# A fused perceiver block in Bass: other PSUM banks for the last tile, small work moved from GpSimd to VectorE, and a new hand-written order on every engine

## The chip, the cores and the metric

The kernel runs on one core of a Trainium2 chip. Times are microseconds (us) of the device for one execution of the whole kernel. The engines are TensorE (PE), VectorE (DVE), ScalarE (ACT) and GpSimd (POOL); SyncE (SP) issues the loads and stores. They run side by side, each takes its own instructions strictly in the order in which they are written, and they wait for each other by semaphores.

## What is computed

Three residual layers on x of 32 x 32 rows of 256 numbers (1024 rows in all):

```python
x = x + xattn(layernorm(x), ctx)      # 16 heads of 16, 257 context rows of 192 for each of the 32 batches
x = x + attn(layernorm(x))            # retention: q k' * decay @ v, group norm, silu gate, plus a gelu branch
x = x + ffn(layernorm(x))             # gelu(x W1' + b1) W2' + b2, W1 and W2 ternary

# xattn
scores = einsum('bhid,bhjd->bhij', q, k) * scale
out = softmax(where(mask, scores, -max)) @ v @ Wo
# attn, on x_ = rmsnorm(x) * rms_w
q, k, v, ff = split(x_ @ w_qkvff.T, [C, 2*C, 3*C])
y = ((xpos(q) @ xpos(k).T) * decay) @ v
y = silu(x @ w_gated.T + b) * (groupnorm(y) * gn_w + gn_b) @ w_proj.T + b_proj
out = x + gelu(ff) @ w_ff.T + y
```

## The kernel before

The 1024 rows are T = 8 tiles (u or t = 0 to 7) of 128 rows, and a tile holds four batches b. For each batch the cross attention has its stages: context_transposed and keys and values (products with the context, each split in an f16 high and low part), scores for four groups of heads g, exps on ACT, probs_transposed (the f32 probabilities, turned on PE), attend. These are written stage(t, b) or stage(t, b, g). After attention a tile goes through stages written stage(u): OT and WO (output projection, result x1), TR (transpose of the normed x), QK, GA, VR and FFN (products for q and k, gate, v and the gelu branch), T2 (transpose of the rotated q and k), ST (scores of the retention), Y (times v), ACCff, YT and ACC (output of the layer, x2), T3 (transpose of the normed x2), Ha and Hb (hidden units of the FFN, half each), O2 (its output). A stage's name stands on several engines: Ha is 16 matmuls on PE, four gelus on ACT and the high part on DVE, and low_a on POOL gives its low part.

**Order.** No scheduler sets it. Each engine has a function step(t) with a list of run(stage, ...) calls, and a table moved that says "play these items right behind that item". In step t the attention of tile t runs, and between its items the stages of tiles t-1, t-2 and t-3. run_steps or a loop plays all steps. So PE's matmuls of several tiles are interleaved, until behind step 7 only the stages of tiles 6 and 7 are left: the tail.

**Banks.** PSUM has eight banks of 512 f32 columns. Attention has p_ct, p_kv, p_s0, p_s1, p_pt and p_o, one tile each; all stages of a whole tile share the two halves of p_r, called r0 and r1. A stage that writes r0 must wait until the last reader of r0 is done, which is what waits like `need(pe, sem("x2_ready"), u)` in TR or `need(pe, sem("h_g_ready"), 8 * u - 4)` in T2 stand for.

**Names used below.** wkv_lo is the low part of the key and value weights (wkv_low, L1153), last_t and v_last belong to the 257th context row (last_taken, last_values), and last_products is a dozen matmuls for it. SP waits for v_last before it goes on with the loads of vl, xq and the weights. ternary is four operations on DVE that round W1 and W2. gate_out computes gate (L1303). r_queries (L1702) spreads the four heads' queries into rbd for ST, v_blocks (L1685) spreads v into vbd for Y; rbd and vbd lie in w2_n, so the profile calls both w_n. low_hidden (L1649) is low_a and low_b; its tiles lie in w1_t and are called w_t. qk_sum is L1679, qk and qk_t lie in scratch. xu is the rms-normed x (L1257).

## Time and profile before

| | us |
|---|---|
| three runs | 391.93, 390.83, 392.45 |
| median | 391.93 |
| the profiled execution | 390.62 |
| its span, first to last instruction | 388.6 |

Busy time in the profiled span of 388.6 us:

| engine | busy us | share |
|---|---|---|
| PE (matmul) | 337.3 | 87% |
| PE (weight load) | 269.9 | 69% |
| DVE | 290.6 | 75% |
| ACT | 250.7 | 65% |
| POOL | 246.6 | 63% |

The mean clock granted to PE is 0.939 of 2.4 GHz. In the profile the ends of matmuls are modelled, and a matmul starts before the one ahead of it is over, so the distance of two starts says what one costs. A share of busy time is an average over stretches that differ: at the start the engines wait for loads and for each other, in the middle PE is nearly full, and in the tail all run one behind the other.

### The profile page before, as it was taken

How to read it: one execution, taken by the hardware profiler on the slowest of the kernel's cores; microseconds unless marked ns; L12 is line 12 of the kernel's file. 1: busy time of each engine (PE TensorE's matmuls, PEld its weight loads, DVE VectorE, ACT ScalarE, POOL GpSimd, SP SyncE). 2: the span in 40 equal slices, each digit the busy share in tenths (PEclk: the TensorE clock that was granted, in tenths of full speed). 3: DMA queues.
4: the chain of work that ended last, by engine and by line, in shares of the span. 5: the costliest groups of instructions: out<-in, count | busy, mean ns of one | idle time of the engine just before them, and what ended most of it. 6: DMA issues, size and time to landing. Idle time of an engine off the chain costs nothing.

```text
span 388.6 us, 11726 instructions
## 1 busy us (share of the span) xinstructions
PE 337.3 (87%) x4148; PEld 269.9 (69%) x4148; DVE 290.6 (75%) x854; ACT 250.7 (65%) x634; POOL 246.6 (63%) x398
## 2 busy tenths in 40 slices
PE   0868778999999999999999999999999997776646
PEld 0546466787787878887888787878887776544434
DVE  1236888999899699979997999799979978442331
ACT  3148874896977976797779767976787475014002
POOL 2342469545978598659866976796678528635612
PEclk9999968999999999999999999999999999579656
DMA  6189654111210211121112111211100000000000
GB/s 196 51 258 277 128 98 117 30 29 44 69 29 29 57 30 30 42 57 30 29 43 57 30 30 42 56 30 29 42 24 18 13 3 17 0 0 2 13 2 13
DMA packets 33336, 20.31 MB, mean 52 GB/s; under 512 B 12704, under 2 KB 32384, under 8 KB 33280
## 3 DMA queue, kind: packets, MB, share of 16 engines
q1 hardware_dynamic: 32832, 19.18, 18.8%
q8 instruction: 34, 0.56, 0.6%
q10 hardware_dynamic: 448, 0.39, 0.3%
q14 instruction: 22, 0.18, 0.2%
HBM read 18.47 MB, written 1.10 MB: 50 GB/s over the span
## 4 chain that ended last, share of the span: by engine, by line
PE 58%; DVE 16%; issue 10%; ACT 7%; POOL 6%; SPq 1%; DMA 1%; DVEq 0%; POOLq 0%; ACTq 0%
PE p_pt L484 6%; PE p_r L689 3%; PE p_r L512 3%; PE p_s L469 3%; ACT w_n L961 2%; PE p_ct L429 2%; PE p_r L700 2%; PE p_r L530 2%; DVE sm L1176 2%; PE p_r L569 2%; DVE v_s L1153 2%; DVE p_lo L1153 2%; PE p_kv L441 2%; PE p_r L570 2%; POOL y_rstd L1712 2%
## 5 line engine op out<-in xcount | busy, mean ns | idle before, releaser
L925 ACT ACTIVATE prob_raw<-sm,neg_max 128x257 f32<-128x257 f32 x128 | 64.2, 504 | 5.7 <-DVE neg_max L1176 5.5
L1176 DVE CUSTOM_DVE_ANT_0 sm<-p_s,mask_b 128x257 f32<-128x257 f32 x128 | 50.3, 418 | 10.4 <-PE p_s L471 9.3
L1153 DVE SCALAR_TENSOR_TENSOR p_lo<-p_pt,p_hi 128x512 f16<-128x512 f32 x64 | 43.6, 682 | 6.4 <-ACT p_hi L891 6.2
L891 ACT ACTIVATE p_hi<-p_pt 128x512 f16<-128x512 f32 x64 | 38.0, 594 | 15.8 <-PE p_pt L484 15.8
L484 PE MATMUL p_pt<-ident,prob_raw 128*128 128x128 f32 x256 | 41.0, 283 | 5.3 <-DVE p_lo L1153 3.5
L484 PEld LDWEIGHTS p_pt<-ident,prob_raw 128*128 128x128 f32 x256 | 28.0, 142 | 13.5 <-ACT prob_raw L925 7.2
L1583 POOL TENSOR_TENSOR c<-ctx_s,c 128x384 f16<-128x384 f32 x32 | 30.6, 956 | 5.6 <-ACT c L891 5.5
L501 PE MATMUL p_o<-v_s,p_hi 128*128 128x64 f16 x256 | 29.4, 194 | 1.0 <-DVE p_lo L1153 0.9
L1198 DVE COPY o_raw<-p_o 32x64 f32<-32x64 f32 x128 | 27.3, 213 | 3.7 <-PE p_o L503 0.7
L502 PE MATMUL p_o<-v_s,p_hi 128*128 128x64 f16 x256 | 29.4, 194 | 0.0
L503 PE MATMUL p_o<-v_s,p_lo 128*128 128x64 f16 x256 | 29.4, 194 | 0.0
L1649 POOL TENSOR_TENSOR w_t<-w_n,w_t 128x512 f16<-128x512 f32 x16 | 18.6, 1168 | 14.4 <-DVE w_t L1265 14.4
L891 ACT ACTIVATE c_t<-p_ct 128x768 f16<-128x768 f16 x32 | 25.8, 806 | 3.1 <-PE p_ct L429 3.1
L891 ACT ACTIVATE k_hi<-p_kv 128x512 f16<-128x512 f32 x32 | 19.1, 596 | 11.6 <-PE p_kv L445 11.4
L1153 DVE SCALAR_TENSOR_TENSOR k_lo<-p_kv,k_hi 128x512 f16<-128x512 f32 x32 | 22.0, 688 | 4.7 <-ACT k_hi L891 4.7
L501 PEld LDWEIGHTS p_o<-v_s,p_hi 128*128 128x128 f16 x256 | 23.8, 98 | 2.4 <-issue 2.3
L1611 POOL TENSOR_TENSOR o_sum<-o_raw,last_pv 128x128 f32<-128x128 f32 x16 | 7.3, 454 | 28.6 <-DVE rsum L1192 19.5
L925 ACT ACTIVATION_READ_ACCUMULATOR prob_raw<-sm,neg_max 128x1 f32 x128 | 24.7, 193 | 0.0
L1712 POOL TENSOR_TENSOR y_rstd<-y_ve,halves 128x16 f32<-128x16 f32 x8 | 23.3, 2917 | 0.7
L891 ACT ACTIVATE v_s<-p_kv 128x512 f16<-128x512 f32 x32 | 19.0, 595 | 7.2 <-PE p_kv L457 7.2
L1153 DVE SCALAR_TENSOR_TENSOR v_s<-p_kv,v_s 128x512 f16<-128x512 f32 x32 | 21.9, 683 | 2.4 <-ACT v_s L891 2.3
L502 PEld LDWEIGHTS p_o<-v_s,p_hi 128*128 128x128 f16 x256 | 23.2, 98 | 0.5
(220 smaller groups left out, 1228.2 us busy)
## 6 DMA issues: line engine op xcount, KB each, us to landing
ctx_s<-in_ctx SPq DMA_DIRECT2D x32, 192.0 KB, 3.2
mask_b<-mask_dram SPq DMA_DIRECT2D x32, 64.2 KB, 3.1
w_n<-in_w SPq DMA_DIRECT2D x2, 1024.0 KB, 10.2
qkvff_n<-in_qkvff SPq DMA_DIRECT2D x1, 1280.0 KB, 6.7
xq<-in_x SPq DMA_DIRECT2D x8, 128.0 KB, 3.2
xr<-in_x SPq DMA_DIRECT2D x8, 128.0 KB, 3.0
out<-qkvff_n SPq DMA_DIRECT2D x8, 128.0 KB, 2.4
vl<-vl_dram SPq DMA_DIRECT2D x4, 224.0 KB, 5.3
```

What stands on the lines that cost most here:

```text
L484: last = nc.tensor.transpose(p_pt[:, at:at + P], prob[:, par, 2 * pair + i, P * j:P * j + P], ident[:, :])
L501: mm(o, p_hi[:, pair, 2 * i + j, :], v_s[:, b, j, g, 0, :], start=(j == 0), stop=False)
L502: mm(o, p_hi[:, pair, 2 * i + j, :], v_s[:, b, j, g, 1, :], start=False, stop=False)
L503: last = mm(o, p_lo[:, pair, 2 * i + j, :], v_s[:, b, j, g, 0, :], start=False, stop=(j == 1))
L891: return nc.scalar.activation(o, i, ACT.Copy, scale=scale)
L925: nc.scalar.activation(prob[:, par, g, :], sm[:, g, :], ACT.Exp, bias=neg_max[:, g:g + 1], scale=-1.0, accum_out=sums[:, b, g:g + 1]).then ...
L1153: return v.scalar_tensor_tensor(out=o, in0=x, scalar=scale, in1=high, op0=ALU.mult, op1=ALU.subtract)
L1176: v.tensor_tensor_reduce(sm[:, g, :], p_s[half][:, 0:M], mask_b[:, b, :], -(HD ** -0.5), HUGE, ALU.add, ALU.min, neg_max[:, g:g + 1]).then ...
L1198: v.tensor_copy(o_raw[rows, par, :, :], own).then_inc(sem("o_taken"), 1)
L1583: g_.tensor_tensor(c_16[:, par, :, CC:], ctx_s[:, b, :, :], c_16[:, par, :, 0:CC], ALU.subtract).then_inc(sem("lo_done"), 1)
L1649: g_.tensor_tensor(h_lo[:, part, :], h_g[:, part, :], h_hi[:, part, :], ALU.subtract).then_inc(sem("h_lo_ready"), 1)
L1712: g_.tensor_tensor(y_rstd[:, :], y_ve[:, :], halves[:, 0, :], ALU.pow).then_inc(sem("y_rstd_ready"), 1)
```

## The change

1. **Banks of the last tile.** A function bank(u, stage) gives r0 and r1 as before for tiles 0 to 6, and for tile 7 a bank of attention. The waits that guarded the shared bank fall away for tile 7, and for T3, Ha, Hb and O2 of tile 6 too. FFN and VR wait for x_hi and x_lo themselves.
2. **From POOL to DVE, for tile 7 alone.** r_queries(7) becomes last_r_queries, low_a(7) and low_b(7) become last_low_hidden, the same operations on the same operands.
3. **Order.** The lists step(t) and the tables moved are new on all four engines. The start changes (wkv_low, ident_half, last_taken, the first context_transposed, constants and mask_values), each step does, and so does the end. SP's program is unchanged.

```diff
+        SHARED = {"OT": r1, "WO": r1, "TR": r0, "QK": r1, "GA": r0, "FFN": r0, "VR": r1, "T2": r1, "Y": r0, "ACC": r0,
+                  "YT": r1, "T3": r1, "Ha": r1, "Hb": r0, "O2": r1, "ST0": r0, "ST1": r1}
+        LAST = {"OT": p_kv, "WO": p_kv, "TR": p_ct, "QK": p_pt, "GA": p_s[0], "FFN": p_o, "VR": p_s[1], "T2": p_kv,
+                "Y": p_ct, "ACC": p_pt, "YT": p_kv, "T3": p_s[0], "Ha": p_o, "Hb": p_ct, "O2": p_s[1],
+                "ST0": p_s[0], "ST1": p_s[1]}
+
+        def bank(u, stage):
+            return (LAST if u + 1 == T else SHARED)[stage]
...
             def TR(u):
                 pe.wait_ge(sem("xn_ready"), u + 1)
                 pe.wait_ge(sem("xu_ready"), u + 1)
-                need(pe, sem("x2_ready"), u)
+                if u + 1 < T:
+                    need(pe, sem("x2_ready"), u)
+                o = bank(u, "TR")
...
             def ST(u):
-                apart(pe, (sem("rbd_ready"), u + 1), (sem("ff_g_ready"), u + 1), (sem("h_g_ready"), 8 * u),
-                      (sem("y_ready"), u))
+                if u + 1 < T:
+                    apart(pe, (sem("rbd_ready"), u + 1), (sem("ff_g_ready"), u + 1), (sem("h_g_ready"), 8 * u),
+                          (sem("y_ready"), u))
+                else:
+                    apart(pe, (sem("rbd_last_ready"), 1), (sem("gate_b_ready"), u + 1), (sem("vr_ready"), u + 1))
...
+            def last_r_queries():
+                dve.wait_ge(sem("qk_t_ready"), T)
+                dve.wait_ge(sem("st_done"), T - 1)
+                for m in range(2):
+                    last = v.tensor_tensor(
+                        rbd[:, m, :, :, :],
+                        qk_t[:, m, :].rearrange("p (b r) -> p b r", b=TB).unsqueeze(2).broadcast_to([P, TB, A, S]),
+                        head_mask[:, :].unsqueeze(1).unsqueeze(3).broadcast_to([P, TB, A, S]), ALU.mult)
+                last.then_inc(sem("rbd_last_ready"), 1)
+
+            def last_low_hidden(half):
+                part = slice(4 * half, 4 * half + 4)
+                dve.wait_ge(sem("h_hi_ready"), 2 * T - 1 + half)
+                v.tensor_tensor(h_lo[:, part, :], h_g[:, part, :], h_hi[:, part, :], ALU.subtract
+                                ).then_inc(sem("h_lo_last_ready"), 1)
...
+                (Y, 7): [(FFN, 7), (ACCff, 7)],
...
             def step(t):
                 run(scores, t, 0, 0)
                 run(scores, t, 0, 1)
...
-                run(values, t, 1)
+                run(context_transposed, t, 2)
                 run(scores, t, 1, 0)
                 run(scores, t, 1, 1)
                 run(ST, t - 2)
-                run(context_transposed, t, 2)
+                run(values, t, 1)
                 run(attend, t - 1, 3, 1)
```

In the tail PE's order of stages was TR 7, QK 7, GA 7, T3 6, FFN 7, VR 7, Ha 6, Hb 6, T2 7, O2 6, ST 7, Y 7, ACCff 7, YT 7, and is now TR 7, T3 6, Ha 6, QK 7, GA 7, Hb 6, T2 7, VR 7, O2 6, ST 7, Y 7, FFN 7, ACCff 7, YT 7. Ahead of it, Y 6, OT 7, WO 7, YT 6, ACCff 6, ACC 6 became Y 6 (four attention items earlier), OT 7, YT 6, WO 7, ACCff 6, ACC 6.

The start, on DVE. Before (a row is number, line, operation, output<-inputs; ident is ident16, q_mv and xnq belong to q_norm, low parts are SCALAR_TENSOR_TENSOR):

```order
1 L1429 CAST ident<-ident 128x128
2 L1153 SCALAR_TENSOR_TENSOR wkv_lo<-prob_raw,wkv_hi 128x1536
3 L1433 COPY last_t<-p_r 128x32
4 L1434 COPY last_t<-p_r 64x32
5 L1203 BN_STATS q_stats<-xq 128x6
6 L1205 BN_AGGR q_mv<-q_stats 128x2
7 L1214 TENSOR_SCALAR xnq<-xq,q_mv,q_rstd 128x256
8 L1444 TENSOR_SCALAR v_last<-p_r 32x64 x4
9 L1220 TENSOR_TENSOR q_lo<-p_r,q_hi 128x256
10 L1451 TENSOR_TENSOR kl_lo<-p_r,kl_hi 128x64
```

and now:

```order
1 L1261 BN_STATS q_stats<-xq 128x6
2 L1263 BN_AGGR q_mv<-q_stats 128x2
3 L1508 COPY last_t<-p_r 128x32
4 L1509 COPY last_t<-p_r 64x32
5 L1272 TENSOR_SCALAR xnq<-xq,q_mv,q_rstd 128x256
6 L1519 TENSOR_SCALAR v_last<-p_r 32x64 x4
7 L1504 CAST ident<-ident 128x128
8 L1526 TENSOR_TENSOR kl_lo<-p_r,kl_hi 128x64
9 L1211 SCALAR_TENSOR_TENSOR wkv_lo<-prob_raw,wkv_hi 128x1536
10 L1278 TENSOR_TENSOR q_lo<-p_r,q_hi 128x256
```

The two copies of last_t and the statistics moved ahead; wkv_lo moved from the first place behind v_last, just ahead of q_lo.

One turn between two steady steps on DVE; the same rows repeat in every step. Rows up to `k_lo` of the next tile's second batch; w_t is the high part of the hidden units (Ha, Hb), scratch is qk_t of T2, v_s the low part of values. Before:

```order
512 L1153 SCALAR_TENSOR_TENSOR v_s<-p_kv,v_s 128x8x64
513 L1265 CAST w_t<-w_n 128x512 x2
514 L1283 COPY scratch<-p_r 128x512
515 L1153 SCALAR_TENSOR_TENSOR p_lo<-p_pt,p_hi 128x512
516 L1198 COPY o_raw<-p_o 32x64 x4
...
521 L1153 SCALAR_TENSOR_TENSOR k_lo<-p_kv,k_hi 128x2x256
522 L1203 BN_STATS q_stats<-xq 128x6
524 L1310 TENSOR_TENSOR qkvff_n<-p_r,qkvff_n 128x256
525 L1303 SCALAR_TENSOR_TENSOR gate<-gate_th,gate_b 128x256
```

and now:

```order
510 L1211 SCALAR_TENSOR_TENSOR p_lo<-p_pt,p_hi 128x512
511 L1362 SCALAR_TENSOR_TENSOR gate<-gate_th,gate_b 128x256
512 L1323 CAST w_t<-w_n 128x512
513 L1211 SCALAR_TENSOR_TENSOR v_s<-p_kv,v_s 128x8x64
...
518 L1341 COPY scratch<-p_r 128x512
519 L1323 CAST w_t<-w_n 128x512
520 L1261 BN_STATS q_stats<-xq 128x6
522 L1211 SCALAR_TENSOR_TENSOR p_lo<-p_pt,p_hi 128x512
523 L1256 COPY o_raw<-p_o 32x64 x4
...
528 L1211 SCALAR_TENSOR_TENSOR k_lo<-p_kv,k_hi 128x2x256
```

The gate operation moved from behind k_lo to the head of this row, and the two high parts no longer stand side by side.

The tail on DVE, from the last products of QK(7) to ST(7). Before:

```order
711 L1297 TENSOR_TENSOR scratch<-p_r,sin_t 128x256
712 L1288 SCALAR_TENSOR_TENSOR gate_b<-p_r,b_gate 128x256
713 L1240 TENSOR_TENSOR f_lo<-p_r,f_hi 128x256
714 L1265 CAST w_t<-w_n 128x512 x2
715 L1283 COPY scratch<-p_r 128x512
716 L1310 TENSOR_TENSOR qkvff_n<-p_r,qkvff_n 128x256
717 L1303 SCALAR_TENSOR_TENSOR gate<-gate_th,gate_b 128x256
718 L1316 TENSOR_TENSOR st<-p_r,decay 128x256 x2
```

and now:

```order
718 L1356 TENSOR_TENSOR scratch<-p_pt,sin_t 128x256
719 L1323 CAST w_t<-w_n 128x512
720 L1346 SCALAR_TENSOR_TENSOR gate_b<-p_s,b_gate 128x256
721 L1323 CAST w_t<-w_n 128x512
722 L1341 COPY scratch<-p_kv 128x512
723 L1436 TENSOR_TENSOR w_n<-scratch,head_mask 128x512 x2
724 L1369 TENSOR_TENSOR qkvff_n<-p_r,qkvff_n 128x256
725 L1375 TENSOR_TENSOR st<-p_s,decay 128x256 x2
```

Each high part w_t stands by itself, T2's copy is followed by the two operations of last_r_queries (w_n), and gate is gone from here (it now follows y_ss of tile 7).

## Rows read from the trace of the kernel before

**Rows 1.** Busy time of each engine by stretch; the first line names the columns.
```profile
core 0: us, PE busy (x) PEld busy (x) DVE busy (x) ACT busy (x) POOL busy (x), PEclk, DMA share, GB/s
0.00:24.00 24.00, 11.33 (x57) 7.86 (x58) 6.02 (x16) 6.96 (x12) 9.23 (x21) 1.00 0.48 130
24.00:62.00 38.00, 27.91 (x250) 20.64 (x248) 27.30 (x74) 27.48 (x70) 18.00 (x24) 0.90 0.76 192
215.50:253.70 38.20, 37.55 (x511) 31.12 (x508) 34.11 (x103) 29.77 (x77) 28.93 (x50) 1.00 0.16 40
348.97:350.34 1.37, 1.37 (x26) 1.35 (x25) 0.42 (x1) 0.69 (x2) 1.37 (x2) 1.00 0.00 0
361.90:385.80 23.90, 15.53 (x110) 11.24 (x110) 5.84 (x14) 3.09 (x10) 7.91 (x9) 0.50 0.00 1
```

**Rows 2.** Order of time on DVE at the start: start, duration, line, operation.
```profile
8.40 1.80 DVE L1153 SCALAR_TENSOR_TENSOR wkv_lo<-prob_raw,wkv_hi 128x1536 f16<-128x1536 f32 x1 [5.18 <-ACT wkv_hi L891]
10.12 0.18 DVE L1433 COPY last_t<-p_r 128x32 f32<-128x32 f32 x1
...
15.94 0.60 DVE L1444 TENSOR_SCALAR v_last<-p_r 32x64 f32<-32x64 f32 x4 [2.98 <-PE p_r L775]
```

**Rows 3.** Order of time on PE at the start; in brackets idle time and releaser.
```profile
16.99 2.07 PE L561 MATMUL p_r<-xq_t,wq 128*128 128x128 f32 x8 [0.47 <-ACT xq_t L891]
...
22.42 0.27 PE L469 MATMUL p_s<-k_hi,qbd_hi 64*128 64x257 f16 x1 [1.47 <-POOL qbd_lo L1629]
...
56.03 0.27 PE L441 MATMUL p_kv<-c_t,wkv_hi 128*128 128x256 f16 x1 [1.63 <-DVE v_s L1153]
```

**Rows 4.** Order of time on PE, turn of a steady step, values(t,1).
```profile
253.96 0.28 PE L453 MATMUL p_kv<-wkv_hi,c_t 128*128 128x256 f16 x1 [0.19 <-DVE k_lo L1153]
```

**Rows 5.** Order of time on DVE, turn to step 7 and tail.
```profile
292.24 1.86 DVE L1303 SCALAR_TENSOR_TENSOR gate<-gate_th,gate_b 128x256 f32<-128x256 f32 x1
...
326.39 0.44 DVE L1303 SCALAR_TENSOR_TENSOR gate<-gate_th,gate_b 128x256 f32<-128x256 f32 x1
...
338.60 0.35 DVE L1257 TENSOR_SCALAR xu<-xn,rnrm 128x256 f32<-128x256 f32 x1
```

**Rows 6.** Order of time on POOL: start, turn to step 7, tail.
```profile
8.70 2.26 POOL L1583 TENSOR_TENSOR c<-ctx_s,c 128x384 f16<-128x384 f32 x1
...
11.90 0.91 POOL L1583 TENSOR_TENSOR c<-ctx_s,c 128x384 f16<-128x384 f32 x1
...
291.93 1.89 POOL L1685 TENSOR_TENSOR w_n<-vr,batch_mask 128x1024 f32<-128x1024 f32 x1
...
348.68 1.28 POOL L1679 TENSOR_TENSOR scratch<-scratch 128x512 f32<-128x512 f32 x1 [3.18 <-DVE scratch L1297]
...
355.06 1.15 POOL L1649 TENSOR_TENSOR w_t<-w_n,w_t 128x512 f16<-128x512 f32 x1 [4.41 <-DVE w_t L1265]
...
357.69 2.04 POOL L1702 TENSOR_TENSOR w_n<-scratch,head_mask 128x512 f32<-128x512 f32 x2
359.69 2.07 POOL L1685 TENSOR_TENSOR w_n<-vr,batch_mask 128x1024 f32<-128x1024 f32 x1
```

**Rows 7.** Order of time on PE: ACCff in a steady step, then the tail.
```profile
229.35 1.99 PE L689 MATMUL p_r<-wff,ff_g 128*128 128x256 f32 x8
...
330.78 0.82 PE L512 MATMUL p_r<-ident,o_c 128*64 128x64 f32 x16 [1.39 <-POOL o_c L1615]
...
342.51 0.41 PE L594 MATMUL p_r<-ident,xn 128*128 128x128 f32 x2 [0.61 <-DVE x L1363]
...
354.67 0.63 PE L657 MATMUL p_r<-ident,scratch 128*128 128x128 f32 x4
...
361.91 1.08 PE L679 MATMUL p_r<-w_n,st 128*32 128x64 f32 x32 [1.42 <-POOL w_n L1685]
364.19 3.78 PE L689 MATMUL p_r<-wff,ff_g 128*128 128x256 f32 x8 [1.20 <-DVE y_ctr L1329]
368.84 1.12 PE L512 MATMUL p_r<-ident,y_n 128*64 128x64 f32 x16 [0.87 <-DVE y_n L1340]
```

More of the change, by code:

```diff
@@ L58, with runner @@
 SLOTS = 5
-def runner(moved, started):
-    away = {item for items in moved.values() for item in items} | set(started)
+def runner(moved, elsewhere):
+    away = {item for items in moved.values() for item in items} | set(elsewhere)
     def play(item):
@@ L521, in OT @@
                     pe.wait_ge(sem("job_lo"), 13)
-                last = heads_transposed(r1, [o_c[:, b, :] for b in range(TB)])
+                last = heads_transposed(bank(u, "OT"), [o_c[:, b, :] for b in range(TB)])
                 last.then_inc(sem("ot_done"), 1)
@@ L688, in ACCff @@
                 for e in range(4):
-                    mm(r0[:, 0:C], ff_g[:, e, :], wff[:, e, :], start=(e == 0), stop=False)
+                    mm(bank(u, "ACC")[:, 0:C], ff_g[:, e, :], wff[:, e, :], start=(e == 0), stop=False)
             def YT(u):
-                more = u + 1 < T
+                more = u + 2 < T
                 apart(pe, (sem("y_n_ready"), u + 1), (sem("x1_ready"), u + 2 if more else 0))
-                heads_transposed(r1, [y_n[:, b, :, :] for b in range(TB)]).then_inc(sem("yt_done"), 1)
+                heads_transposed(bank(u, "YT"), [y_n[:, b, :, :] for b in range(TB)]).then_inc(sem("yt_done"), 1)
             def ACC(u):
@@ L699, in ACC @@
                 for h in range(2):
-                    last = mm(r0[:, 0:C], y_t[:, h, :, :], wproj[:, h, :], start=False, stop=(h == 1))
+                    last = mm(bank(u, "ACC")[:, 0:C], y_t[:, h, :, :], wproj[:, h, :], start=False, stop=(h == 1))
                 last.then_inc(sem("acc_done"), 1)
@@ new lines, in _ @@
+                (XT, 0): [(context_transposed, 0, 0)],
+                (Q, 0): [(context_transposed, 0, 1)],
+                (keys, 0, 0): [(scores, 0, 0, 0)],
+                (values, 0, 0): [(context_transposed, 0, 2)],
+                (scores, 0, 0, 1): [(scores, 0, 0, 2)],
+                (scores, 0, 1, 0): [(probs_transposed, 0, 0, 0)],
+                (scores, 0, 1, 3): [(values, 0, 1), (weights, 0, 'qkvff', 0), (weights, 1, 'qkvff', 1)],
+                (context_transposed, 0, 3): [(probs_transposed, 0, 0, 1), (weights, 2, 'qkvff', 2)],
@@ new lines, in _ @@
+                (keys, 1, 3): [(weights, 13, 'proj', 0)],
+                (scores, 1, 3, 1): [(GA, 0)],
+                (attend, 1, 2, 0): [(FFN, 0)],
+                (context_transposed, 2, 2): [(ST, 0)],
+                (keys, 6, 3): [(context_transposed, 7, 0)],
+                (ACC, 4): [(context_transposed, 7, 1)],
+                (attend, 6, 2, 0): [(scores, 7, 0, 0)],
+                (attend, 6, 2, 1): [(scores, 7, 0, 1)],
+                (attend, 6, 3, 0): [(scores, 7, 0, 2), (scores, 7, 0, 3), (ST, 5), (attend, 6, 3, 1),
+                                    (keys, 7, 1), (Y, 5), (probs_transposed, 7, 0, 0)],
@@ new lines, in _ @@
+                (context_transposed, 7, 2): [(OT, 6), (values, 7, 1), (WO, 6), (attend, 7, 0, 0)],
+                (scores, 7, 1, 1): [(probs_transposed, 7, 0, 1), (keys, 7, 2), (YT, 5), (ACCff, 5), (ACC, 5)],
+                (scores, 7, 1, 3): [(probs_transposed, 7, 1, 0), (TR, 6)],
+                (values, 7, 2): [(QK, 6), (GA, 6)],
+                (scores, 7, 2, 1): [(keys, 7, 3), (T3, 5), (FFN, 6), (VR, 6)],
+                (scores, 7, 2, 3): [(Ha, 5)],
+                (probs_transposed, 7, 1, 1): [(Hb, 5), (T2, 6)],
@@ L854, in step @@
                 run(probs_transposed, t, 1, 0)
+                run(Q, t + 1)
                 run(attend, t, 0, 1)
+                run(scores, t, 2, 2)
+                run(scores, t, 2, 3)
+                run(keys, t, 3)
                 run(YT, t - 2)
@@ L1087, in _ @@
+                (squares_sum, 7): [(T3, 6)],
+                (Hb, 6): [(VR, 7), (GA, 7)],
+                (y_squares, 7): [(FFN, 7)],
             }
@@ L1764, in _ @@
             }
-            run = runner(moved, [(context_low, 0, 0)])
+            run = runner(moved, [(r_queries, 7), (low_a, 7), (low_b, 7)])
             def step(t):
                 run(last_key, t, 1)
-                run(v_blocks, t - 2)
-                run(queries, t, 3)
+                run(context_low, t, 2)
+                run(output_scaled, t - 1, 1)
+                run(low_a, t - 3)
+                run(low_b, t - 3)
+                run(r_queries, t - 2)
                 run(q_norm, t + 1)
+                run(gates, t - 2)
+                run(context_low, t, 3)
@@ L1789, in step @@
+                run(out_bias, t - 2)
                 run(queries, t + 1, 1)
                 run(queries, t + 1, 2)
-                run(last_value, t, 2)
-                run(output_scaled, t, 1)
-                run(qk_sum, t - 1)
-                run(out_bias, t - 2)
-                run(context_low, t + 1, 2)
-                run(low_a, t - 2)
-                run(low_b, t - 2)
-                run(r_queries, t - 1)
-            for t in range(-1, T + 2):
+                run(v_blocks, t - 1)
@@ L1801, in _ @@
+            for t in range(-1, T + 3):
                 step(t)
```

500 lines of the change are left out of this document (263 added, 237 removed).

## The prediction, written before the changed kernel was run

> **What bounds the kernel now.** I read the busy time by stretch first [rows 1]. The profiled execution took 390.62 us, its span 388.6, and 2.0 us lie outside the span; the change touches none of these. The span falls into four parts. The start, 0 to 24 us: PE is busy 11.33. The first step, 24 to 62: PE 27.91 of 38.00, so some 10 us in which PE waits. The steady steps (the row from 215.50 stands for five alike): PE 37.55 of 38.20, so PE's own work is the step, and DVE with 34.11 is close behind. Last, from 330.80, where attention is over: 58 us in which no engine is full. The chain of waits there runs through every engine in turn, and in its last 24 us the clock granted to PE is 0.50 of full (1.2 GHz), where it was 1.00 at 349, behind a run of matmuls.
>
> So three different questions decide: how early the first attention item gets going and how well step 0 fills PE; whether the steady step can lose its 0.65 us of idle PE, or gets a new wait; and how much of the tail's chain goes.
>
> **Start.** In the chain at the start DVE spends 1.80 us on wkv_lo before it copies last_t at 10.12 [rows 2]; last_products (L772 to L775) needs that copy, and v_last follows at 15.94, when these matmuls are over. The changed order puts the statistics of xq (0.41) and last_t ahead, and wkv_lo behind v_last. Nothing else holds last_t: last_n and xq are loaded ahead of the mask, and POOL was done with the mask at 8.70 [rows 6]. So last_t can be there near 8.3 instead of 10.3, and v_last, which these matmuls released at 15.94, at about 12.8. That is 3.1 us earlier, as the first context transposes, which stood ahead of last_products on PE, now come behind as well. SP's queue, which waits for v_last before it loads vl, xq and the weights, moves by the same 3.1. But wkv_lo now stands between v_last and the first keys: v_last 0.60, two small copies (about 0.4), then 1.80, which gives 12.8 + 2.8 = 15.6. On PE the query projection (2.07, L561 [rows 3]) and two context transposes stand between, to about 17.2. The first keys followed the projection directly, at 16.99 + 2.07 less their overlap, 18.9. So 1.7 us are left of the 3.1; the queries on POOL, which released the first scores at 22.42 [rows 3], hang on the same projection and move along. I take 1.8.
>
> In step 0 PE waits for v_s, which stands on DVE behind long ternary operations (1.63 us before 56.03 is the largest [rows 3]). The new order puts p_lo and masks between the four ternary operations and brings more of tile 0's attention ahead of them. The sum of DVE and ACT work in this step is unchanged, 27.30 and 27.48 of 38.00 us [rows 1], so there is room. Bounds: nothing back, or half of the 10 us. I take 2.2, a little more than the one wait that the order plainly addresses, because other single-buffered loops (p_kv, p_pt) keep their latencies. Start and first step together: **-4.0** (bounds -1.5 and -7).
>
> **Steady steps.** Every engine's order changes here too. On PE, values(t,1) now stands behind ST and not ahead of it. That takes away the wait of PE for k_lo (0.19 before 253.96 [rows 4]) and gives DVE 1.1 us more for st ahead of Y, where the rest of the 0.65 lies. Against it stands DVE's queue: k_lo(t,1) is the last of a row of a dozen operations there, and gate_out now comes ahead of the row. A gate operation of 0.44 us (326.39) took 1.86 us at 292.24 [rows 5], while POOL ran v_blocks from 291.93 to 293.82 [rows 6]: it ended when POOL's operation did. In the new order POOL's v_blocks again falls beside gate_out, so the 1.4 us of stretch stay in DVE's row, and I find DVE some 0 to 1 us late for keys(t,1) and values(t,1). The gain cannot pass 0.65 a step; a loss of 0.4 a step is as easy. I take 0.3 for five steps: **-1.5** (bounds +2 and -3.3). In the last attention step PE's list of stages is the same, Y(6) included, and the order now ends with two turns of the one bank p_pt (transpose, ACT copy, DVE low part) with less of PE's work between them, since O2(5) and ST(6) moved ahead. Some 1.3 us are lost there, and about as much won from waits ahead: **0** (bounds +1.5 and -1.5).
>
> **The tail**, counted from OT(7), which starts at 330.78 [rows 7]. Each number in brackets is the same event before, from the rows.
> - y_n(6) is ready by then, so YT(6) follows OT(7) at once, WO(7) at 1.8, ACCff(6) and ACC(6) from 3.8. At 1.2 GHz the eight matmuls of ACCff take 3.78 (at 2.4 they took 1.99) [rows 7], ACC's four about 1.5, so ACC(6) is done at 9.0 and x2 at 9.5.
> - TR(7) waited for x2 (0.61 us of idle, at 342.51), because it used x2's bank. With its own bank it waits for xu, and in the new DVE order rms_norm(7) stands behind ACC(6) and its statistics: xu at 10.9 where it was 8.2 (338.60 + 0.35 [rows 5]). So TR(7) starts at 11.0 [11.7]: the freed bank gives only 0.7.
> - T3(6) and Ha(6) now come ahead of QK(7): QK(7) ends at about 17 and POOL's sum qk starts at 18.7, where it was 17.9 (348.68 [rows 6]). Nothing is won so far.
> - T2(7) stood behind FFN, VR, Ha and Hb and the bank r1, at 354.67 [23.9], though POOL's sum qk was ready at 348.68 + 1.28 [19.2]. Now it follows the sum (1.28) directly: 20.0. **This is the freed bank that counts, 3.9 us.**
> - The spread of the queries took POOL 2.04, behind two h_lo of 1.15 each, and ended at 359.73 [29.0]; v_blocks followed with 2.07 [rows 6], and released Y. On DVE two operations with 128x512 outputs: the nearest rows are gate's 0.44 for 128x256 on DVE [rows 5], which doubled less the fixed part is some 0.7, and POOL's own 1.02. I take 0.70 each. T2 with its copy takes 1.4: 20.0 + 1.4 + 1.4 = 22.8.
> - POOL meanwhile has low_a, low_b and v_blocks: 20.0 + 1.15 + 1.15 + 2.07 = 24.4. DVE's spread reads two tensors of SBUF, as gate_out does, and POOL's operations beside it read SBUF. By rows 5 and 6 one of them waits for the other: the spread ends at 24 to 25, or v_blocks does at 25. ST and st (0.75 each) and Y follow: Y(7) at about 25.8 [31.1]. **-5.3.**
> - FFN(7), which was done early, now stands on PE between Y(7) and ACCff(7): 24 matmuls, which took 1.3 us at 348.97 at a granted clock of 1.00 [rows 1], so 2.7 at 0.50, and a gelu of about 0.6 ahead of ACCff's 1.99 or 3.78. Behind Y's 1.08 that is 5.1 to 8.4 us after Y's start; YT(7) began 6.93 after it (361.91 to 368.84), released by y_n. So 0 or +1.5, and I take +0.8.
> - h_lo of the last tile on DVE: about 0.65 in place of 1.15, and only the first half is on the path: -0.5. The small rest (the other banks of T3, Ha, Hb, O2) had no wait.
>
> Tail: -5.3 + 0.8 - 0.5 = **-5.0** (bounds -3 and -8.5).
>
> **The rule that weighs against the move to DVE.** POOL's own operation of 0.91 us (c, at 11.90) took 2.26 at 8.70, beside DVE's wkv_lo from 8.40 to 10.20 [rows 2, 6]: it ended 0.76 after DVE's. The Trainium skill, SBUF — State Buffer, section "SBUF: two separate sides", says that a VectorE operation with two SBUF inputs and a GpSimd operation that reads SBUF exclude each other for the whole instruction, whichever starts first. The trace agrees, in both directions. Without this exclusion the spread would end at 22.8, Y(7) would start at 24.4 and the tail would come to -6.4.
>
> **Sum.** -4.0 - 1.5 + 0 - 5.0 = -10.5, so 380.1 for an execution like the profiled one. The median of the three runs is 1.3 above it: 391.9 - 10.5 = **381.4 us**.
>
> **Rivals.**
> - *PE keeps 2.4 GHz and DVE and POOL interleave well.* Ha(6), QK, GA and Hb(6) are now dense in front of T2, so the clock may be up earlier and stay up through Y, FFN and ACCff. QK and GA at full clock give 1.5 us, Y, ACCff and the missing +0.8 give 1.5, the steady step gives its whole 0.65: 391.9 - 4.0 - 3.3 - 8.0 = 376.6. For it: the clock was 1.00 in FFN, behind QK and GA [rows 1]. Against: it was back at 0.50 from 361.9 [rows 1], behind 1.2 us and more of idle PE at T2, ST and Y, and the new pauses around TR and T3 are as long. Chance 0.2.
> - *DVE and POOL exclude each other at each place where they meet.* Spread and v_blocks run in turn (ends of both near 26), the steady steps gain nothing, step 0 keeps its waits behind ternary: -1.8 + 0 - 3 = -4.8, 387. For it: rows 5 and 6. Against: both engines meet as often before the change. Chance 0.22.
> - *The end on the other side: DVE's row in the steady step becomes the bound.* If every SBUF operation of POOL in that row (v_blocks, key copies, context_low) holds DVE, k_lo(t,1) and v_lo(t,1) come late for keys(t,2) by 2 us and more in each of six steps, and PE, in order, stands. It decides from 10.5 / 6 = 1.75 us a step; at 2.5 the time is 391.9 + 4.5 = 396. DVE's 34.11 of 38.20 is the reason to name it; that the stretches are in the 34.11 already speaks against it. Chance 0.05.
> - *The banks were not what the tail waited for,* and the head is held by loads: only the DVE spread helps, about 1 us. That T2 ran 4.7 us after its data was ready speaks against it. About 391. Chance 0.03.
>
> **How the numbers follow.** Forecast 0.5 (378.5 to 385), rivals as above. A measurement can tell some 0.5%, 2 us, from no change. Faster by more: 0.5 + 0.2 + 0.22 = 0.92; same 0.04; slower 0.04 (the case at 396, less the part of it that stays near 0). The range 376 to 388 leaves out about a fifth: the ends of the first two rivals and the last two.
>
> **What would show it.** The first scores near 20.6 instead of 22.42. A steady step of 37.6 to 38.2, with PE's waits ahead of keys and values. TR(7) 11 us after OT(7) and released by xu, T2(7) at 20, Y(7) near 26; the two spread operations on DVE longer than 0.7, or v_blocks longer than 2.07; FFN(7)'s gelu as the releaser of ACCff(7). It is wrong if step 0 is no shorter, if a steady step is over 38.6, or if the clock in the tail differs much.

## The result and the profile after

The changed kernel takes 387.1 us (median of 20 runs, 384.24 to 389.94), the kernel before, in as many runs, 390.81 (386.64 to 392.95). The ratio is 0.9936, 95% interval [0.9909, 0.9963]. The prediction was 381.4 us. So the direction came out, and the size did not: 2.5 to 3.7 us were won, by ratio and by medians, where 10.5 were forecast. The ratio and its interval are of fast executions alone, none more than 1.5% above the fastest of its kernel, and the medians are of all. The time lies inside the stated range of 376 to 388, near its upper end.

The profiled execution took 387.10 us, its span is 385.3 (390.62 and 388.6 before). Busy time by stretch, in the columns of [rows 1]; the third row is one steady step, the last a stretch of the tail:

```profile
core 0: us, PE busy (x) PEld busy (x) DVE busy (x) ACT busy (x) POOL busy (x), PEclk, DMA share, GB/s
0.00:24.00 24.00, 13.33 (x75) 9.27 (x76) 7.35 (x20) 8.87 (x15) 10.86 (x24) 1.00 0.54 156
24.00:62.00 38.00, 29.10 (x226) 21.39 (x225) 25.48 (x71) 22.98 (x62) 14.59 (x21) 0.74 0.73 175
211.10:248.70 37.60, 37.43 (x510) 30.95 (x508) 33.26 (x103) 29.38 (x77) 28.96 (x49) 1.00 0.16 41
345.00:385.00 40.00, 24.43 (x242) 18.00 (x242) 18.54 (x32) 8.37 (x23) 13.39 (x13) 0.77 0.02 8
```

A steady step is now 37.60 us long with 0.17 of idle PE, where 38.20 held 0.65 [rows 1]. In the first step PE's clock is 0.74 where it was 0.90. To see where the time went, each landmark on PE is read as lost time: its start, less the sum of what all matmuls ahead of it cost, each at its usual distance to the next one at full clock (taken from the two traces between 100 and 320 us; where a kind is not found there, its short distances elsewhere). That takes out that the two orders have different stages ahead of the same landmark. Worked out from the two traces, the lost time within each stretch, in us:

```
stretch (from one landmark to the next)        before   after   difference   predicted
start to the first scores of tile 0             15.0    12.65      -2.35       -1.8
to the first scores of tile 1 (first step)      18.2    23.4       +5.2        -2.2
to the first scores of tile 6 (five steps)      10.5     9.0       -1.5        -1.5 (steady)
to WO(7) (step 6 and last attention)            11.5    12.5       +1.0         0
WO(7) to the last matmul                        33.2    27.05      -6.1        -5.0
```

The first step is what failed; the rest sums to -9, near the -8.3 that the prediction has for it. These are differences of two single executions, and part of the tail's 6.1 is the clock of just these two (see the tail, in the part on why the prediction was wrong).

**Start.** DVE and then PE:

```profile
7.96 0.16 DVE L1508 COPY last_t<-p_r 128x32 f32<-128x32 f32 x1
...
12.67 0.60 DVE L1519 TENSOR_SCALAR v_last<-p_r 32x64 f32<-32x64 f32 x4 [1.45 <-PE p_r L805]
...
13.70 1.75 DVE L1211 SCALAR_TENSOR_TENSOR wkv_lo<-prob_raw,wkv_hi 128x1536 f16<-128x1536 f32 x1
```

```profile
20.40 0.27 PE L479 MATMUL p_s<-k_hi,qbd_hi 64*128 64x257 f16 x1 [1.47 <-POOL qbd_lo L1713]
...
34.56 0.63 PE L494 MATMUL p_pt<-ident,prob_raw 128*128 128x128 f32 x4 [1.69 <-DVE p_lo L1211]
...
47.82 0.19 PE L511 MATMUL p_o<-v_s,p_hi 128*128 128x64 f16 x1 [1.37 <-DVE p_lo L1211]
...
51.88 0.56 PE L759 MATMUL p_r<-abs_sum,ones 128*128 128x2 f32 x2 [1.69 <-ACT scratch L1090]
```

last_t is there at 8.0 and v_last at 12.67 (15.94 before, [rows 2]); wkv_lo follows it, 13.70 to 15.45, and the first scores start at 20.40 in place of 22.42 [rows 3]. The other three rows are PE's longest waits in the first step: for p_lo (1.69 and 1.37), and for the sums of weights on ACT (1.69). The wait of 1.63 for v_s [rows 3] went. Waits for p_lo were there before too, at another place, and the longest of the step was one of them:

```profile
60.83 0.63 PE L484 MATMUL p_pt<-ident,prob_raw 128*128 128x128 f32 x4 [1.86 <-DVE p_lo L1153]
```

**Tail**, on PE, DVE and POOL. The landmark OT(7) is at 333.38 (330.78 before, [rows 7]).

```profile
333.38 1.12 PE L522 MATMUL p_kv<-ident,o_c 128*64 128x64 f32 x16 [2.32 <-POOL o_c L1699]
...
342.90 0.41 PE L607 MATMUL p_ct<-ident,xn 128*128 128x128 f32 x2 [1.91 <-DVE xu L1315]
...
352.33 0.66 PE L680 MATMUL p_kv<-ident,scratch 128*128 128x128 f32 x4 [1.21 <-POOL scratch L1763]
...
357.81 0.70 PE L694 MATMUL p_s<-w_n,scratch 64*32 64x128 f32 x32 [1.80 <-DVE w_n L1436]
359.46 0.82 PE L705 MATMUL p_ct<-w_n,st 128*32 128x64 f32 x32 [0.95 <-DVE st L1375]
...
363.65 1.99 PE L719 MATMUL p_pt<-wff,ff_g 128*128 128x256 f32 x8 [0.69 <-ACT ff_g L1038]
366.64 0.69 PE L522 MATMUL p_kv<-ident,y_n 128*64 128x64 f32 x16 [1.00 <-DVE y_n L1399]
```

```profile
350.74 0.42 DVE L1323 CAST w_t<-w_n 128x512 f16<-128x512 f32 x1
...
352.33 1.34 DVE L1323 CAST w_t<-w_n 128x512 f16<-128x512 f32 x1 [0.84 <-ACT w_n L1003]
353.60 0.68 DVE L1341 COPY scratch<-p_kv 128x512 f32<-128x512 f32 x1
354.31 3.45 DVE L1436 TENSOR_TENSOR w_n<-scratch,head_mask 128x512 f32<-128x512 f32 x2
```

```profile
350.91 1.37 POOL L1763 TENSOR_TENSOR scratch<-scratch 128x512 f32<-128x512 f32 x1 [7.04 <-DVE scratch L1356]
352.24 1.15 POOL L1733 TENSOR_TENSOR w_t<-w_n,w_t 128x512 f16<-128x512 f32 x1
353.76 1.16 POOL L1733 TENSOR_TENSOR w_t<-w_n,w_t 128x512 f16<-128x512 f32 x1 [0.36 <-DVE w_t L1323]
354.87 2.34 POOL L1769 TENSOR_TENSOR w_n<-vr,batch_mask 128x1024 f32<-128x1024 f32 x1
```

TR(7) starts 9.5 us behind OT(7) and waits for xu (11.0 predicted, 11.7 before), POOL's sum at 17.5 (18.7, 17.9), T2(7) at 18.95 (20.0, 23.9), Y(7) at 26.1 (25.8, 31.1). ACCff(7) is released by the gelu of FFN(7), as forecast. The two operations of the spread on DVE took 3.45 us together (1.15 and 2.38 one by one, overlapping a little), not 1.4.

### The profile page after: what moved, and what is told of

It reads as the page before. It is cut to its first block, busy times and chain, and to the rows that moved or that the text cites. A ratio compares the mean times of both kernels' runs of the same rounds, so it can differ in the third digit from the quotient of the medians.

```text
span 385.3 us, 11734 instructions
## 1 busy us (share of the span) xinstructions
PE 337.5 (88%) x4148; PEld 270.1 (70%) x4148; DVE 293.5 (76%) x858; ACT 249.2 (65%) x634; POOL 241.3 (63%) x394
## 4 chain that ended last, share of the span: by engine, by line
PE 66%; DVE 9%; issue 9%; POOL 8%; ACT 5%; SPq 1%; DMA 1%; DVEq 0%; POOLq 0%; ACTq 0%
PE p_pt L494 6%; PE p_r L719 4%; PE p_s L479 3%; POOL w_t L1733 3%; PE p_r L572 2%; PE p_r L522 2%; PE p_ct L439 2%; PE p_kv L463 2%; PE p_kv L451 2%; PE p_r L541 2%; PE p_o L511 2%; PE p_r L730 2%; PE p_kv L467 2%; PE p_kv L466 2%; PE p_kv L464 2%
## 5 line engine op out<-in xcount | busy, mean ns | idle before, releaser
L1211 DVE SCALAR_TENSOR_TENSOR p_lo<-p_pt,p_hi 128x512 f16<-128x512 f32 x64 | 43.7, 683 | 16.2 <-ACT p_hi L933 15.7
L494 PEld LDWEIGHTS p_pt<-ident,prob_raw 128*128 128x128 f32 x256 | 29.0, 144 | 11.1 <-issue 7.6
L479 PE MATMUL p_s<-k_hi,qbd_hi 64*128 64x257 f16 x128 | 20.6, 284 | 4.1 <-POOL qbd_lo L1713 1.5
L513 PEld LDWEIGHTS p_o<-v_s,p_lo 128*128 128x128 f16 x256 | 23.3, 99 | 0.0
L1685 POOL TENSOR_TENSOR last_pv<-vl,prob_raw 128x64 f32<-128x64 f32 x32 | 9.8, 306 | 20.9 <-ACT prob_raw L967 20.8
```

Source lines behind the costliest of these rows:

```text
L479: mm(o, qbd_hi[rows, m, b, :, :], k_hi[rows, par, m, :], start=True, stop=False)
L494: last = nc.tensor.transpose(p_pt[:, at:at + P], prob[:, par, 2 * pair + i, P * j:P * j + P], ident[:, :])
L513: last = mm(o, p_lo[:, pair, 2 * i + j, :], v_s[:, b, j, g, 0, :], start=False, stop=(j == 1))
L1211: return v.scalar_tensor_tensor(out=o, in0=x, scalar=scale, in1=high, op0=ALU.mult, op1=ALU.subtract)
```

## Experiments

In kernels whose order is a mix, every engine plays its stages from a written list, cut where PE reaches a named stage; on the other engines the cut lies behind what PE needs up to there. Everything else is the changed kernel. Each profile was read as above.

**1. The changed kernel again.**

> The changed kernel once more. Theory: the new order of the first step is what loses the time, because PE pauses at other places there and the clock granted to it then falls to 0.50 for some 20 us of the first 63 (10 before the change). Then this execution shows about 20 us at 0.50 again and the time is 387 +-1.5. Rival: the clock in the first step is a matter of the single execution; then the profile shows about 10 us at 0.50 and a time near 384.5.

387.12 us, ratio 0.9924 [0.9895, 0.9954]. The clock was at 0.50 for 17.1 us of the first 63, against 20.5 in the first profile, and 35.1 us were lost at the first scores of tile 1 (36.0). The long half-clock time belongs to the new order, with some scatter: in the profiles of all the runs below that have this first step and no added matmuls in it, it is 17.1 to 20.5 us up to 66 us, and in those with the first step of before 10.2 (run 6: 13.4).

**2. The order of the first step.** PE's list in old_step0 against the changed kernel; the other engines likewise, up to the first scores of tile 1:

```diff
-last_transposed; last_products; XT 0; context_transposed 0 0; Q 0; context_transposed 0 1; keys 0 0; scores 0 0 0
+last_transposed; context_transposed 0 0; last_products; XT 0; Q 0; keys 0 0; scores 0 0 0; context_transposed 0 1
...
-values 0 1; weights 0 qkvff 0; weights 1 qkvff 1; context_transposed 0 3; probs_transposed 0 0 1
+weights 0 qkvff 0; weights 1 qkvff 1; attend 0 0 0; attend 0 0 1; scores 0 1 2
```

> The changed kernel, but all four engines play the order of before until PE reaches the first scores of tile 1 (start and first step), and the new order from there. Theory: PE's lost time up to there goes back from 36.0 to 33.2 us, so 387.1 - 2.8 = 384.3 us (ratio to before 0.983). Rival (the first step is not the place; the loss is spread over all steps): 387, ratio 0.991.

390.36 us, 1.0004 [0.998, 1.0029]: neither theory. Up to tile 1 only 1.1 us less were lost than in the changed kernel, and the next step, in the new order, lost 4.8 in place of 1.4.

**3. New start, old first step.** As 2, but the changed kernel's list up to the first scores of tile 0.

> The changed kernel with the new order up to the first scores of tile 0 and again from the first scores of tile 1, and the order of before between them. Theory: the start keeps its 2.0 us and the step its old length, so 387.1 - 5.2 = 382 us (0.977). Rival: the earlier start is given back in the first step whatever its order, because loads of weights and context set its pace; then as old_step0, 384.3.

387.14 us, 0.991 [0.9878, 0.9941]. Lost time at tile 1 was 32.2, 3.9 us ahead of the changed kernel, and at tile 2 37.0, level with it. Against run 2, which differs in the start alone, it is 3.2 us faster by the medians and 3.0 ahead at the first query projection (14.1 against 17.1): that is what the new start is worth.

**4. The new order for start and first step only.** The lists of before from the first scores of tile 1 to the end.

> The changed kernel's banks and DVE work, its new order up to the first scores of tile 1, and the order of before for everything behind it (steady steps and tail). Theory: the steady step goes back from 37.60 to 38.2 us (+2.5 in all) and the tail keeps only what bank and DVE work give without the order (I say 4 of the 6.1 us), so 387.1 + 2.5 + 2 = 391.6 (1.002). Rival (the banks alone make the tail, the steady order is worth nothing): 387 (0.991).

387.92 us, 0.9939 [0.9913, 0.9965]. From WO(7) on 28.1 us were lost (before 33.2, changed 27.05). That looks as if the banks and the DVE work gave 5.1 of the tail's 6.1 us without a new order, but some 4 of the 5.1 are matmuls that ran at half clock before and not here, and the waits shrank by about 1 (the sorting stands in the tail's part below). Y(7) starts 28.0 us behind OT(7), 31.1 before and 26.1 in the changed kernel. Up to the first scores of tile 1 this kernel plays the new order from written lists, and it loses there what run 1 loses, so the lists as such cost nothing. Steps in the old order lost 2.4 us each, new ones 1.8.

**5. Old order for two steps.** As 3, but the order of before until the first scores of tile 2.

> The changed kernel with the order of before from the first scores of tile 0 to the first scores of tile 2, and the new order ahead of and behind that. With the old order for tile 0 alone, PE's lost time at the first scores of tile 1 was 32.2 us in place of 36.0, and step 1 gave the gain back (4.8 lost in it; 1.4 in the changed kernel, 1.7 before). Theory: the loss in step 1 came from the seam between two orders, so with both steps in the old order it is not there: lost time at tile 2's first scores near 33, at the end 4 less than in the changed kernel, 383 us (0.981). Rival: behind the earlier start the loads of the weights or of the context come too late for the old order whatever follows; then the loss turns up in step 1 or 2 again and the time stays at 387 (0.991).

382.49 us, 0.9814 [0.9773, 0.9855], 4.6 us less than the changed kernel: the theory. Windows of the first step and of the step of tile 2, the first in the new order:

```profile
24.00:62.00 38.00, 28.94 (x261) 21.76 (x259) 28.42 (x76) 26.04 (x66) 19.48 (x25) 0.87 0.76 187
92.80:131.90 39.10, 37.05 (x517) 30.73 (x516) 33.81 (x101) 31.16 (x77) 30.76 (x53) 1.00 0.18 49
```

The clock in the first step is 0.87 (0.74 in the changed kernel), and 32.0 us were lost at tile 2 in place of 37.4. But the step behind the join loses 3.7 where the changed kernel's third step loses 2.3: the mix pays at its join. The gain in run 3 was eaten by that join, and so was the smaller one in run 2.

**6. Banks alone**: the kernel before with LAST, its own lists and all small work on POOL.

```diff
-                    apart(pe, (sem("rbd_last_ready"), 1), (sem("gate_b_ready"), u + 1), (sem("vr_ready"), u + 1))
+                    apart(pe, (sem("rbd_ready"), u + 1), (sem("gate_b_ready"), u + 1), (sem("vr_ready"), u + 1))
...
-                            pe.wait_ge(sem("h_lo_last_ready"), 1 + f // 4)
+                            pe.wait_ge(sem("h_lo_ready"), 2 * u + 1 + f // 4)
```

> The kernel before, in its own order on every engine, with the banks of attention for tile 7 and nothing moved from GpSimd to VectorE. Theory: T2(7) is held by its place in PE's order (behind Ha, Hb of tile 6) more than by the bank, so the tail gets 1 to 2 us shorter: 389 (0.996). Rival: the freed bank alone brings T2(7) to its data and gives the 3.9 us of the prediction: 387 (0.990).

388.15 us, 0.9954 [0.9927, 0.9982]. PE's OT(7), T2(7) and Y(7), and POOL:

```profile
331.96 0.70 PE L754 MATMUL p_kv<-ident,o_c 128*64 128x64 f32 x16 [1.37 <-POOL o_c L1588]
...
351.05 0.61 PE L909 MATMUL p_kv<-ident,scratch 128*128 128x128 f32 x4
...
360.85 1.08 PE L934 MATMUL p_ct<-w_n,st 128*32 128x64 f32 x32 [1.66 <-DVE st L1381]
```

```profile
348.01 1.28 POOL L1652 TENSOR_TENSOR scratch<-scratch 128x512 f32<-128x512 f32 x1 [1.26 <-DVE scratch L1362]
...
353.33 1.15 POOL L1622 TENSOR_TENSOR w_t<-w_n,w_t 128x512 f16<-128x512 f32 x1 [3.36 <-DVE w_t L1329]
354.84 1.16 POOL L1622 TENSOR_TENSOR w_t<-w_n,w_t 128x512 f16<-128x512 f32 x1 [0.36 <-DVE w_t L1329]
355.96 2.04 POOL L1675 TENSOR_TENSOR w_n<-scratch,head_mask 128x512 f32<-128x512 f32 x2
357.96 1.89 POOL L1658 TENSOR_TENSOR w_n<-vr,batch_mask 128x1024 f32<-128x1024 f32 x1
```

T2(7) starts 19.1 us behind OT(7), before it was 23.9: so the rival was right on T2, and my theory, that its place in PE's order held it, fell. But Y(7) is at 28.9 (31.1 before), so only 2.2 of the 4.8 us arrive there: low_a, low_b, the spread and v_blocks stand in one row on POOL behind the hidden units.

**7. The spread back on POOL.** In the changed kernel's lists:

```diff
-                (T2, 7): [(last_r_queries,)],
...
-                (low_b, 6): [(v_blocks, 7), (y_rstd_, 7)],
+                (low_b, 6): [(r_queries, 7), (v_blocks, 7), (y_rstd_, 7)],
```

> The changed kernel with the spread of tile 7's queries back on GpSimd, behind low_a and low_b and ahead of v_blocks. On VectorE its two operations took 1.15 and 2.38 us. Theory (the two engines take turns): on GpSimd 2.04 + 2.07 in a row end at 359.0 us, Y(7) starts at 359.9 to 360.4 where it started at 359.46, so the time is 0.5 to 1 us longer: 387.9 (0.993). Rival (the spread on VectorE is what shortened the tail): Y(7) at 362, 2.5 us longer: 389.6 (0.998).

384.73 us, 0.9851 [0.9809, 0.9893]: faster than the changed kernel, which neither theory had. POOL and PE:

```profile
354.93 2.04 POOL L1785 TENSOR_TENSOR w_n<-scratch,head_mask 128x512 f32<-128x512 f32 x2
356.92 1.89 POOL L1768 TENSOR_TENSOR w_n<-vr,batch_mask 128x1024 f32<-128x1024 f32 x1
```

```profile
357.02 0.70 PE L694 MATMUL p_s<-w_n,scratch 64*32 64x128 f32 x32 [0.95 <-POOL w_n L1785]
358.96 0.65 PE L705 MATMUL p_ct<-w_n,st 128*32 128x64 f32 x32 [1.24 <-POOL w_n L1768]
```

The spread takes 2.04 on POOL and is ready at 356.97, where DVE had it at 357.76; v_blocks takes 1.89 in place of 2.34. Y(7) starts 0.5 us earlier (358.96 against 359.46). The last matmul started 1.4 us earlier; the other 0.9 lie behind Y(7), where the clock was at 0.50 at other times. The move to DVE is worth nothing in this order; it costs a little.

**8. The low half of the hidden units back on POOL.**

```diff
-                (Ha, 7): [(last_low_hidden, 0)],
-                (Hb, 7): [(last_low_hidden, 1)],
...
-            run = runner(moved, [(r_queries, 7), (low_a, 7), (low_b, 7)])
+            run = runner(moved, [(r_queries, 7)])
```

> The changed kernel with low_hidden of tile 7 back on GpSimd. Prediction's term: 1.15 us on GpSimd against 0.7 on VectorE for the one half on the path, so 0.5 us longer, 387.6 (0.993); O2(7) then starts 4.9 us behind the start of Ha(7) (4.3 in the changed kernel). Rival: the hops between engines change too and it is 1 us longer.

387.52 us, 0.9904 [0.9867, 0.9941]. By the median the 0.5 us is less than the runs can tell; by the trace O2(7) starts 4.85 us behind Ha(7), 4.34 in the changed kernel. On this pair of traces the move pays what was predicted.

**9. Fillers in the tail.** Matmuls without use, in waits of PE, 104 in all (the expectation counts 98):

```diff
+            def warm(n, late):
+                place = r0 if late else p_o
+                for _ in range(n):
+                    mm(place[:, 0:P], qkvff_hi[:, 0, 0:P], qkvff_hi[:, 0, 0:P], start=True, stop=True)
...
+                (ACC, 6): [(warm, 14, 0)],
...
+                (O2, 6): [(warm, 12, 1)],
...
+                (ACC, 7): [(warm, 24, 1)],
```

> The changed kernel with 98 f16 matmuls of 128 columns without use on TensorE in the waits of its tail (14 behind ACC(6), 24 behind ACC(7), 3 to 12 at ten more places), each row sized to end before the wait does. They compute nothing that is used. Theory: the granted clock falls in the tail because PE pauses, so with the pauses filled it stays at 1.00 more of the time, and FFN(7), the hidden units and O2 of tile 7 run in half the time: 2 to 4 us less, 384 (0.984). Rival: the clock stays as it is (27.5 us at 0.50 in the tail) and the added matmuls, twice as long at 0.50, overrun their waits: 0 to 2 us more, 388 (0.994).

383.75 us, 0.9831 [0.978, 0.9882], 3.4 us less than the changed kernel: the theory. From WO(7) on, half-clock matmuls lost about 3 us in place of 8. The window from 345 to 385 us in the kernel before and in this one (0.77 in the changed kernel, above):

```profile
345.00:385.00 40.00, 25.94 (x240) 18.76 (x239) 11.30 (x26) 8.22 (x23) 16.86 (x17) 0.67 0.01 4
```

```profile
345.00:385.00 40.00, 24.53 (x323) 19.64 (x323) 17.77 (x32) 7.89 (x23) 13.61 (x13) 0.95 0.02 8
```

**10. Fillers in the first step.** The same with 74 matmuls in eight waits, into the half of p_r whose readers are done:

```diff
+            def warm(n, job):
...
+                    pe.wait_ge(sem("job_hi"), job)
+                    pe.wait_ge(sem("job_lo"), job)
+                place = bank_of(job - 1) if job else r1
+                for _ in range(n):
+                    mm(place[:, 0:P], ident16[:, :], ident16[:, :], start=True, stop=True)
...
-weights 6 gated 0; keys 0 3; scores 0 2 2; scores 0 2 3; probs_transposed 0 1 1; attend 0 1 0; attend 0 1 1
+weights 6 gated 0; keys 0 3; scores 0 2 2; scores 0 2 3; probs_transposed 0 1 1; attend 0 1 0; warm 14 6; attend 0 1 1
```

> The changed kernel with 74 f16 matmuls of 128 columns without use on TensorE in eight waits of its first step (5 to 16 in each), into a half of p_r that nothing reads then. In the changed kernel matmuls in stretches at a granted clock of 0.50 lost 7.2 us in this step and waits lost 16.2. Theory: the clock falls there behind PE's pauses, so with some of them filled the clock is at 0.50 for 5 to 10 us less and the time is 2 to 3 us less, 384.5 (0.984). Rival: the engines behind PE set the pace of the first step (DVE and ACT), so faster matmuls only wait longer: 387 (0.991), whatever the clock.

383.4 us, 0.9803 [0.9768, 0.9837], 3.7 us less: the theory. In the first step half-clock matmuls lost 3.1 us in place of 7.15, and the waits, with the fillers in them, took about 1 us more than without. The first step:

```profile
24.00:62.00 38.00, 29.61 (x317) 23.05 (x315) 27.83 (x75) 25.62 (x68) 16.21 (x23) 0.95 0.72 178
```

**11. The same fillers in the kernel before** (80 in seven waits).

> The kernel before with 80 f16 matmuls of 128 columns without use in seven waits of TensorE in its first step. In that step of the kernel before, matmuls at a clock of 0.50 lost 3.8 us (7.2 in the changed kernel). Theory (the clock is the larger part of the difference between the two orders): filling wins less here than the 3.7 us it won in the changed kernel, 1 to 2 us: 389 (0.996). Rival: it wins as much, 3.5 us or more: 387 (0.991); then the two orders differ by their waits and not by the clock.

390.3 us, 0.9995 [0.9976, 1.0014]:

```profile
24.00:62.00 38.00, 31.28 (x307) 24.11 (x304) 25.45 (x67) 26.86 (x68) 16.29 (x24) 0.91 0.76 188
```

No gain at all, less than the theory had. The clock in this window was 0.90 without fillers and is 0.91 with them, and the first scores of tile 1 came at 66.7 (65.0). Half-clock matmuls lost about 1.2 us less in the step than before, but the waits, with the fillers in them, took some 2.6 us more: the fillers overran their waits. So the run shows that these 80 cost what they gave, and not that the old order has nothing to win from its clock. Its mean granted clock over the whole execution was 0.952 to 0.963 in all 12 executions and 0.939 to 0.948 in the 17 of the kernel before taken beside them, and yet it was no faster: a higher clock alone is no gain.

**12. Combinations.** All have the spread on POOL. old01_spread has the lists of run 5; all_three adds the fillers of run 9; old01_all_warm adds fillers in the first step too; new_all_warm has the new order throughout and fillers in both places; old012_spread has the order of before until tile 3.

> New start, order of before from the first scores of tile 0 to the first scores of tile 2, new order behind, and tile 7's query spread back on GpSimd. If the two gains (4.6 and 2.4 us by their medians, the second 1.4 by the tail of its profile) add: 382.5 - 1.4 to 2.4 = 380.1 to 381.1 (0.975). Rival: the 2.4 of the spread was mostly scatter of the runs; then 382.

> old01_spread with the 98 matmuls without use of warm_tail. The filled tail gave 3.4 us by the medians. If it adds: 380.6 - 3.4 = 377.2 (0.966). Rival: with the spread on GpSimd the waits of TensorE are at other places, the fillers fit less well and the clock falls again between: 379 (0.971).

> The changed kernel in its new order throughout, with the spread of tile 7's queries on GpSimd and fillers in the first step (74) and in the tail (98). If the gains add: 387.1 - 3.7 (warm_step0) - 3.4 (warm_tail) - 1.4 (the spread, by the trace) = 378.6 (0.968). Rival: gains on the same clock overlap: 380.

> all_three with 80 fillers in the first step too. Theory: with the clock up in both, the order of before for the first two steps is ahead of the new one only by its waits, 1.8 us in the first step, and loses about 2 where the orders join: equal to new_all_warm within 1 us, 378.5 (0.968). Rival: the old order keeps its whole 4.6 us over the new one: 375 (0.960).

> As old01_spread, but the order of before until the first scores of tile 3. In old01_spread the first new step (tile 2) lost 3.7 us on TensorE, where the same step loses 2.3 in the changed kernel and 1.6 before. Theory: the loss belongs to the join, so it moves to tile 3's step and the time is the same within 0.5 us of old01_spread: 382.1 (0.978). Rival: it belongs to step 2, and the time is 1.5 us less: 380.6 (0.974).

```
kernel             median us   ratio to before, 95% interval
old01_spread        382.13     0.9773 [0.974,  0.9806]
all_three           379.89     0.9721 [0.9689, 0.9754]
new_all_warm        380.84     0.9752 [0.9722, 0.9783]
old01_all_warm      381.05     0.9764 [0.9731, 0.9796]
old012_spread       382.07     0.9789 [0.9754, 0.9823]
```

Gains on the same thing overlap: each is 1 to 2.7 us short of the sum that was expected, and the spread on POOL adds 0.4 us to run 5 by the median, inside the scatter. With fillers in both places, the old order of the first steps has no lead over the new one (381.05 and 380.84), its join included. Here too the fillers in the old first step do not pay: without them it is all_three, 379.89, and the first scores of tile 1 come at 61.9, with them at 63.1. old012_spread takes the same time as old01_spread, and its loss of 3.5 us is now in the step of tile 3, while the step of tile 2 lost 1.6: the loss belongs to the join. all_three is 2.8% faster than the kernel before and beats both kernels.

## Why the prediction was wrong in size, by its own steps

**Start: right, a little small.** 2.0 us by the first scores (1.8 forecast); 3.2 us in the whole by runs 2 and 3, since POOL and SP's loads come earlier as well.

**First step: this step failed.** The prediction took 2.2 us of gain, from rows of waits alone ("there is room", on DVE and ACT), with bounds that held no loss: -1.5 for start and step together was the worst, and +2.8 was measured. The sum has no term for the clock in this step. Sorting the first step's lost time by the clock at each matmul gives 3.8 us lost to half-clock matmuls before (the extra time of a matmul that ran while the clock was at 0.50) and 7.15 after (+3.4), and 14.4 and 16.2 in waits (+1.8). So the step lost 5.2 us where 2.2 of gain were forecast, and both parts were missed; a step 0 that is no shorter was also the prediction's own sign of being wrong (tile 1's first scores start at 69.3, before at 65.0). The clock of 0.90 in that stretch stood in [rows 1], and the prediction read the clock only for the tail. Run 5 (old order in the two steps, 4.6 us) and run 10 (new order with its pauses filled, 3.7 us) win most of it back by two ways: run 10 by the clock (half-clock loss 3.1), run 5 by clock and waits (3.3 and 14.4). Run 11 does not tell how much the old order would win from a full clock, since its fillers overran their waits. What stays open is which pause lets the clock fall, and which of the moved items makes the waits longer: several moved at once. On the rule of the Trainium skill, "TensorE: Matmul & The Clock Gate", section "Part 1: The HAM clock gate", that recent activity of the engine sets its clock, the trace agrees: 0.95 in run 10's first step against 0.74, with filler work as the only addition.

**Steady steps: size right, sum by luck.** 0.60 a step was won, the rival's whole 0.65 and not my 0.3; it shows in the last three of the five steps, and step 2 lost 0.7. DVE's row did not become the bound: the case at 396 is out.

**Last attention step**: 1.0 lost with step 6 in place of 0; within the bounds of 1.5.

**Tail: the chain up to Y(7) came out; that the total is near is partly luck** (-6.1, where the prediction had -5.0). Y(7) came 5.0 us nearer to OT(7) (5.3 forecast). But sorted by the clock like the first step, the lost time from WO(7) on is, in us (these sums come out up to 0.8 higher than those of the table above):

```
kernel                               half-clock matmuls   waits
before                                      10.8           23.1
before with fillers in step 0 (run 11)       7.0           24.3
banks alone (run 6)                          8.1           22.9
new banks and DVE work (run 4)               6.7           22.2
changed                                      8.0           19.6
changed, again (run 1)                       8.2           19.8
```

So some 3 us of the 6.1 are clock, for which the sum had no term, and 3.6 are waits. The clock's part is not safely the change's: run 11 plays the same tail as the kernel before and lost 3.9 us less at half clock. In waits the banks alone show 0.2 us, with the DVE work 1.0, and the rest comes only with the new order. The freed bank brings T2(7) 4.8 us forward (3.9 forecast), shown by run 6. The spread on DVE was sized 0.70 an operation and took 1.15 and 2.38, yet its end was forecast rightly (24 to 25 behind OT(7); 24.4), since exclusion was in the sum. What the prediction did not ask is what POOL would have taken in the same place: 2.04 (run 7), so this half of the change gives nothing. FFN(7) between Y(7) and ACCff(7) was put at +0.8; YT(7) starts 7.18 behind Y(7) where it was 6.93, +0.25, as y_n on POOL's chain is late anyway. The low half on DVE: -0.5 forecast, -0.5 in run 8.

**Rivals.** The case at 387 (exclusion everywhere) has the right time for a wrong reason: the steady steps gained, and the first step lost more than it allowed. No case had a loss in the first step.

## What to carry to other kernels

Reordering a stretch in which PE waits must be costed with its clock: read PEclk of the stretch before, and ask whether the new order breaks PE's work by more or fewer pauses; 10 us more at 0.50 cost 3.4 us here, more than any single wait. Before moving an operation to a faster engine, compare it with what its own engine takes at the same moment, not with its old place in that queue: the bank had already freed POOL's time. An order tuned as a whole pays at a join with another one, so undo whole steps and look one step behind the join.
